# Batched attention: transposes of p and the attend for two quads at every other step

**Profile.** One profiled execution on the slowest core, in us unless ns is written; L12 is line 12 of the kernel. 1 busy time (PEld: TensorE's weight loads), 2 busy tenths in 40 slices (PEclk: granted clock), 3 DMA queues, 4 the chain that ended last, 5 costly groups with the idle time before them and its releaser, 6 DMA issues.

```text
span 988.7 us, 30537 instructions
## 1 busy us (share of the span) xinstructions
PE 969.8 (98%) x8452; PEld 825.5 (83%) x8452; DVE 824.4 (83%) x1797; ACT 837.0 (85%) x1796; POOL 778.9 (79%) x1031
## 2 busy tenths in 40 slices
PE   5999999999999999999999999999999999999996
PEld 4888888888888888888888888888888888888885
DVE  4888888888888888888888888888888888888885
ACT  3888888888888888888888888888888888888885
POOL 4888787787878788887878878787888878788783
PEclk9999999999999999999999999999999999999998
DMA  7787888888788888878888888888888788888854
GB/s 122 151 175 166 182 177 167 170 185 175 163 182 176 170 170 184 175 162 177 184 168 170 184 171 166 182 177 170 169 181 179 162 182 179 169 169 184 175 121 139
DMA packets 703058, 168.31 MB, mean 170 GB/s; under 512 B 538688, under 2 KB 703040, under 8 KB 703040
## 3 DMA queue, kind: packets, MB, share of 16 engines
q1 hardware_dynamic: 702752, 167.96, 81.4%
q10 hardware_dynamic: 288, 0.13, 0.0%
HBM read 67.37 MB, written 67.11 MB: 136 GB/s over the span
## 4 chain that ended last, share of the span: by engine, by line
PE 97%; DVE 1%; POOL 1%; DMA 0%; ACT 0%; issue 0%; SPq 0%; POOLq 0%; DVEq 0%; ACTq 0%
PE prod L231 18%; PE prod L227 18%; PE prod L228 18%; PE att_ps L255 15%; PE pt_ps L239 9%; PE t_ps L212 6%; PE t_ps L210 6%; PE t_ps L211 6%; POOL xt_lo L424 0%; DMA w_in<-in_L_rec_Wk_dram 0%; DMA v_swapped<-ev 0%; DVE xt L360 0%; POOL xt_hi L422 0%; ACT ev L297 0%; DVE mv_lo L344 0%
## 5 line engine op out<-in xcount | busy, mean ns | idle before, releaser
L424 POOL TENSOR_TENSOR xt_lo<-xt,xt_hi 128x512 fp32r<-128x512 f32 x256 | 332.1, 1297 | 20.5
L231 PE MATMUL prod<-mv_hi,xt_lo 128*128 128x384 f32 x1024 | 345.4, 337 | 0.0
L227 PE MATMUL prod<-mv_hi,xt_hi 128*128 128x384 f32 x1024 | 344.7, 337 | 0.5 <-ACT scores L307 0.5
L228 PE MATMUL prod<-mv_lo,xt_hi 128*128 128x384 f32 x1024 | 343.7, 336 | 0.0
L297 ACT COPY ev<-prod 128x512 f32<-128x512 f32 x512 | 300.0, 586 | 9.1 <-PE prod L231 2.0
L386 DVE TENSOR_TENSOR y_pre<-att_ps,ev 128x512 f32<-128x512 f32 x256 | 177.1, 692 | 134.0 <-PE att_ps L255 134.0
L431 POOL TENSOR_TENSOR shifted<-scores,row_max 128x256 f32<-128x256 f32 x256 | 157.0, 613 | 163.9 <-DVE row_max L364 163.9
L307 ACT COPY scores<-prod 64x256 f32<-64x256 f32 x512 | 187.8, 367 | 110.4 <-PE prod L231 104.2
L228 PEld LDWEIGHTS prod<-mv_lo,xt_hi 128*128 128x128 f32 x1024 | 192.7, 188 | 11.8
L227 PEld LDWEIGHTS prod<-mv_hi,xt_hi 128*128 128x128 f32 x1024 | 192.5, 188 | 11.9 <-issue 1.5
L231 PEld LDWEIGHTS prod<-mv_hi,xt_lo 128*128 128x128 f32 x1024 | 192.4, 188 | 0.0
(11 more groups left out here) (30 smaller groups left out, 978.3 us busy)
## 6 DMA issues: line engine op xcount, KB each, us to landing
x_in<-in_r_x_dram SPq DMA_DIRECT2D x512, 128.0 KB, 3.2
out_dram<-y_out SPq DMA_DIRECT2D x128, 512.0 KB, 3.3
v_swapped<-ev SPq DMA_DIRECT2D x256, 128.0 KB, 2.4
w_in<-in_L_rec_Wr_dram ACTq DMA_DIRECT2D x1, 64.0 KB, 2.0
w_in<-in_L_rec_Wq_dram SPq DMA_DIRECT2D x1, 64.0 KB, 2.2
w_in<-in_L_rec_Wv_dram ACTq DMA_DIRECT2D x1, 64.0 KB, 2.3
w_in<-in_L_rec_Wk_dram SPq DMA_DIRECT2D x1, 64.0 KB, 2.4
```

Of the source, the lines that this page charges most:

```text
L227: pe.matmul(o, xh, mv_hi[:, r % 2, t], start=True, stop=False)
L228: pe.matmul(o, xh, mv_lo[:, r % 2, t], start=False, stop=False)
L231: last = pe.matmul(o, xl, mv_hi[:, r % 2, t], start=False, stop=True)
L424: pool.tensor_tensor(xt_lo[:, r % XT_RING], xt[:, r % 2], xt_hi[:, r % XT_RING], ALU.subtract).then_inc(xt_lo_ready, 1)
```

**Old kernel.**

| | before |
|---|---|
| median of 3 runs | 990.5 us (990.4 to 991.35) |
| the profiled execution, its own time | 990.62 us |
| its span in the trace | 988.7 us |
| TensorE matmul (PE) busy | 969.8 us, 98% |
| TensorE weight load (PEld) busy | 825.5 us, 83% |
| VectorE (DVE) busy | 824.4 us, 83% |
| ScalarE (ACT) busy | 837.0 us, 85% |
| GpSimd (POOL) busy | 778.9 us, 79% |
| chain of waits that ended last, share of PE | 97% |
| granted TensorE clock, mean | 0.995 |

**Reference program.**

```python
q = jnp.einsum('bmd,de->bme', x, Wq)
k = jnp.einsum('bmd,de->bme', x, Wk)
v = jnp.einsum('bmd,de->bme', x, Wv)
r = jnp.einsum('bmd,de->bme', x, Wr)
scores = jnp.einsum('bme,bne->bmn', q, k)
alphas = jax.nn.softmax(scores, axis=2)
new_e = jnp.einsum('bmn,bne->bme', alphas, v)
return jax.nn.relu(r + new_e)
```

**Change tried.**

`transpose_p` and `attend` run only at even steps, for the two quads i-4 and i-3 together. The four transposes of two quads fill one whole PSUM bank (`pt_ps`, of which half was used before), VectorE copies that bank in one instruction of 512 columns at every other step, and the attend of two quads writes the two halves of each of the two `att_ps` banks. The residual is still added one quad at a time, now for quad i-4, and ScalarE rectifies quad i-5. `p_norm` has four buffers instead of two, and `p_t` twice its size.

```diff
--- before.py
+++ after.py
@@ -76,15 +77,15 @@
         row_sum = sb("row_sum", [P, 2, T, 1])
         row_inv = sb("row_inv", [P, 2, T, 1])
         warm = sb("warm", [P, 1])
-        p_norm = sb("p_norm", [P, 2, T, M])
-        p_t = sb("p_t", [P, 2, 2, P])
+        p_norm = sb("p_norm", [P, 4, T, M])
+        p_t = sb("p_t", [P, 2, C, 2, P])
         y_pre = sb("y_pre", [P, 2, 2, 2 * D])
         y_out = sb("y_out", [P, SLOTS, C, 2, 2, D])
 
         t_ps = ps("t_ps", [P, 512])
         prod = ps("prod", [P, T, 512])
         pt_ps = ps("pt_ps", [P, 512])
-        att_ps = ps("att_ps", [P, 2, 512])
+        att_ps = ps("att_ps", [P, 2, C, 2 * D])
 
         qk_loaded = sem("qk_loaded")
         rv_loaded = sem("rv_loaded")
@@ -211,7 +212,7 @@
                 pe.matmul(t_ps[:], g_lo[:], xh, start=False, stop=False)
                 pe.matmul(t_ps[:], g_hi[:], xl, start=False, stop=True).then_inc(t_ready, 1)
 
-            def product(j, k, r, pair):
+            def product(j, r, pair, attended=None):
                 if pair == 0:
                     pe.wait_ge(t_lo_ready, j + 1)
                     if not past(j, 2):
@@ -226,49 +227,55 @@
                     xl = xt_lo[:, r % XT_RING, t * P:(t + 1) * P]
                     pe.matmul(o, xh, mv_hi[:, r % 2, t], start=True, stop=False)
                     pe.matmul(o, xh, mv_lo[:, r % 2, t], start=False, stop=False)
-                    if t == T - 1 and exists(j - 3):
-                        await_attend(*at(j, k, r, -3))
+                    if t == T - 1 and attended:
+                        await_attend(*attended)
                     last = pe.matmul(o, xl, mv_hi[:, r % 2, t], start=False, stop=True)
                 last.then_inc(prod_ready, 1)
 
-            def transpose_p(j, r):
-                pe.wait_ge(p_ready, j + 1)
-                if past(j, 1):
-                    pe.wait_ge(pt_copied, j)
-                for h in range(2):
-                    last = pe.transpose(pt_ps[:, h * P:(h + 1) * P],
-                                        p_norm[:, r % 2, 2 * h:2 * h + 2].rearrange("p a b -> p (a b)"), ident[:])
+            def transpose_p(c, r):
+                pe.wait_ge(p_ready, c * C + C)
+                if past(c, 1):
+                    pe.wait_ge(pt_copied, c)
+                for q in range(C):
+                    for h in range(2):
+                        last = pe.transpose(pt_ps[:, (q * 2 + h) * P:(q * 2 + h + 1) * P],
+                                            p_norm[:, (r + q) % 4, 2 * h:2 * h + 2].rearrange("p a b -> p (a b)"),
+                                            ident[:])
                 last.then_inc(pt_ready, 1)
 
-            def await_attend(j, k, r):
-
-                pe.wait_ge(pt_copied, j + 1)
+            def await_attend(c, k, r):
+
+                pe.wait_ge(pt_copied, c + 1)
                 pe.wait_ge(v_moved[r // C], k * 32 + 32)
-                if past(j, 1):
-                    pe.wait_ge(y_added, j)
-
-            def attend(j, r):
-                for h in range(2):
-                    for e, b in ((0, 0), (1, 1), (0, 1), (1, 0)):
-                        half = slice(e * M, (e + 1) * M)
-                        v = ev[half, r % EV_RING, 1, e, h] if e == b else v_swapped[half, r % EV_RING, h]
-                        last = pe.matmul(att_ps[b * M:(b + 1) * M, e, h * D:(h + 1) * D],
-                                         p_t[half, r % 2, h, b * M:(b + 1) * M], v, start=True, stop=True)
-                        if h == 1:
-                            last.then_inc(att_ready, 1)
+                if past(c, 1):
+                    pe.wait_ge(y_added, c * C)
+
+            def attend(r):
+                for q in range(C):
+                    for h in range(2):
+                        for e, b in ((0, 0), (1, 1), (0, 1), (1, 0)):
+                            half, n = slice(e * M, (e + 1) * M), (r + q) % EV_RING
+                            v = ev[half, n, 1, e, h] if e == b else v_swapped[half, n, h]
+                            last = pe.matmul(att_ps[b * M:(b + 1) * M, e, q, h * D:(h + 1) * D],
+                                             p_t[half, r // C % 2, q, h, b * M:(b + 1) * M], v, start=True, stop=True)
+                            if q == 1 and h == 1:
+                                last.then_inc(att_ready, 1)
 
             def step(i, k, r):
-                if exists(i - 3):
-                    transpose_p(i - 3, (r - 3) % U)
+                j, kj, rj = at(i, k, r, -4)
+                c = kj * SLOTS + rj // C
+                attended = r % C == 0 and exists(j)
+                if attended:
+                    transpose_p(c, rj)
                 if exists(i + 1):
                     project_t(i + 1, (r + 1) % U)
                 if exists(i):
-                    product(i, k, r, 0)
-                    product(i, k, r, 1)
-                elif exists(i - 3):
-                    await_attend(*at(i, k, r, -3))
-                if exists(i - 3):
-                    attend(i - 3, (r - 3) % U)
+                    product(i, r, 0)
+                    product(i, r, 1, (c, kj, rj) if attended else None)
+                elif attended:
+                    await_attend(c, kj, rj)
+                if attended:
+                    attend(rj)
 
             run(pe, step, -1, QUADS + 3)
 
@@ -322,8 +329,8 @@
             def step(i, k, r):
                 if exists(i + 1):
                     round_t(i + 1, (r + 1) % U)
-                if exists(i - 4):
-                    rectify(*at(i, k, r, -4))
+                if exists(i - 5):
+                    rectify(*at(i, k, r, -5))
                 if exists(i):
                     copy_prod(i, r, 0)
                     copy_scores(i, r)
@@ -331,7 +338,7 @@
                 if exists(i - 1):
                     exponentials(i - 1, (r - 1) % U)
 
-            run(act, step, -1, QUADS + 4)
+            run(act, step, -1, QUADS + 5)
 
         @block.vector
         def _(dve):
@@ -373,23 +380,25 @@
                     dve.wait_ge(p_ready, j - 1)
                 dve.reciprocal(row_inv[:, r % 2], row_sum[:, r % 2]).then_inc(inv_ready, 1)
 
-            def copy_pt(j, r):
-                dve.wait_ge(pt_ready, j + 1)
-                if past(j, 2):
-                    dve.wait_ge(att_ready, j * 4 - 4)
-                dve.tensor_copy(p_t[:, r % 2].rearrange("p h m -> p (h m)"), pt_ps[:, 0:2 * P]).then_inc(pt_copied, 1)
-
-            def add_residual(j, r):
-                dve.wait_ge(att_ready, j * 4 + 4)
+            def copy_pt(c, r):
+                dve.wait_ge(pt_ready, c + 1)
+                if past(c, 2):
+                    dve.wait_ge(att_ready, c * 4 - 4)
+                dve.tensor_copy(p_t[:, r // C % 2].rearrange("p q h m -> p (q h m)"), pt_ps[:]).then_inc(pt_copied, 1)
+
+            def add_residual(j, c, r):
+                dve.wait_ge(att_ready, c * 4 + 4)
                 if past(j, 2):
                     dve.wait_ge(y_ready, j - 1)
-                dve.tensor_tensor(y_pre[:, r % 2], att_ps[:, :, 0:2 * D],
+                dve.tensor_tensor(y_pre[:, r % 2], att_ps[:, :, r % C],
                                   ev[:, r % EV_RING, 0].rearrange("p e h d -> p e (h d)"), ALU.add)\
                    .then_inc(y_added, 1)
 
             def step(i, k, r):
-                if exists(i - 3):
-                    copy_pt(i - 3, (r - 3) % U)
+                j, kj, rj = at(i, k, r, -4)
+                c = kj * SLOTS + rj // C
+                if r % C == 0 and exists(j):
+                    copy_pt(c, rj)
                 if exists(i - 2):
                     sums(i - 2, (r - 2) % U)
                     inverses(i - 2, (r - 2) % U)
@@ -399,10 +408,10 @@
                     transpose_x(*at(i, k, r, 3))
                 if exists(i - 1):
                     maximum(i - 1, (r - 1) % U)
-                if exists(i - 3):
-                    add_residual(i - 3, (r - 3) % U)
-
-            run(dve, step, -3, QUADS + 3)
+                if exists(j):
+                    add_residual(j, c, rj)
+
+            run(dve, step, -3, QUADS + 4)
 
         @block.gpsimd
         def _(pool):
@@ -431,16 +440,16 @@
                 pool.tensor_tensor(shifted[:, r % 2], scores[:, r % 2],
                                    row_max[:, r % 2].broadcast_to([P, T, M]), ALU.subtract).then_inc(shift_ready, 1)
 
-            def normalise(j, r):
+            def normalise(j, k, r):
                 pool.wait_ge(inv_ready, j + 1)
-                if past(j, 2):
-                    pool.wait_ge(pt_ready, j - 1)
-                pool.tensor_tensor(p_norm[:, r % 2], probs[:, r % 2],
+                if past(j, 4):
+                    pool.wait_ge(pt_ready, k * SLOTS + r // C - 1)
+                pool.tensor_tensor(p_norm[:, r % 4], probs[:, r % 2],
                                    row_inv[:, r % 2].broadcast_to([P, T, M]), ALU.mult).then_inc(p_ready, 1)
 
             def step(i, k, r):
                 if exists(i - 2):
```

(2 more changed lines are left out.)

**Forecast.** TensorE was taken to bound the kernel, busy 98% of the span; 0.33 us of seam saved less 0.10 added, 0.23 us times 128 pairs, gives 29 us less, 961.5 us; with small waits 963 us, range 953 to 979.

**Effect.** Run time went down by 1.6%.

| | before | after |
|---|---|---|
| median | 990.87 us (990.4 to 991.35, 4 runs) | 975.52 us (974.96 to 975.83, 4 runs) |
| ratio | | 0.9843, 95% interval 0.9829 to 0.9856 |
| span of the profiled execution | 988.7 us | 973.8 us |
| PE busy | 969.8 us, 98% | 948.5 us, 97% |
| PEld, DVE, ACT, POOL busy | 825.5, 824.4, 837.0, 778.9 us | 827.3, 794.1, 826.5, 778.3 us |

The account below looks back on a forecast made before the run.

Parts of the forecast that it names:

- the way in: Product's end to attend: takes 0.25 us, of which 0.14 us is seam, paid once in two steps after the change.
- the way out: Attend to transposes: takes 0.22 us, of which 0.11 us is seam, paid once in two steps after the change.
- the short gap: Between two products: four transposes and a projection fill about 1.27 us, just enough against 1.10 us held by ScalarE's scores copy.
- small waits: In the short steps: lift the forecast from the sum's 961.5 us to 963 us.
- Product to transposes: New seam where transposes follow a product directly, put at 0.10 us by the other seams.
- four transposes: Batched transposes of two quads between two products, put at about 0.40 us, from 0.20 us for two.
- Attend to projection: Projection right behind an attend: no seam counted; the only seam added was product to transposes.
- a seam of 0.08 us between transposes and projection: Transposes to projection: 0.08 us estimated, part of 0.33 us of seam per step, to be paid once in two steps.
- 0.23 us per pair: Net saving per pair of steps: 0.33 us of seam saved less 0.10 us for the added seam.
- The way to 1004 us: Short step: ScalarE late, scores copied 0.5 us later, gap 1.60 us, 0.33 us lost per pair, 42 us in all.

**Why the prediction was right in its direction and range, and where its steps missed.**

The prediction was 963 us with a range of 953 to 979; measured were 975.5. Faster was right, and the gain was 15.4 us where 27.5 were forecast, so the size was off by nearly half of it.

**The main cause.** TensorE bounds the kernel, and going into and out of the attend on 64x64 quarters costs time in which no new matmul starts: before the change 0.14 us on the way in (0.25 us from the product's end to the second group, less one group of 0.11) and 0.11 us on the way out (0.22 less 0.11). The change pays that once for two quads, and keeps the scores copy out of the way because the batched transposes fill the short gap. With two steps more of lag and twice the buffers for p_norm, where TensorE waits for nothing but the scores copy, a pair of steps took 7.29 us and the kernel 964.2 us; with the same batched transposes but the attend back to one quad per step it took 7.57 us and 998.5 us. That is 0.28 us per pair and 34 us for batching the attend, when the transposes are batched too (the second kernel had the change's own lag, but an attend stood before its transposes and they did not wait).

The weight loads show where the time lies. Weight loads of TensorE in the changed kernel, at the way in and at the way out:

```profile
504.88 0.14 PEld L259 LDWEIGHTS att_ps<-ev,p_t 64*64 64x64 f32 x2 [0.25 <-issue]
...
505.91 0.19 PEld L211 LDWEIGHTS t_ps<-xt_hi,g_hi 128*128 128x128 f32 x1 [0.17 <-issue]
```

Inside a product or a projection a load starts with the matmul before its own, 0.17 to 0.23 us ahead; at these two points it starts only with its own matmul, 0.25 and 0.17 us after the loads before it ended. No semaphore wait stands between the last matmul of a product and the attend. By the Trainium skill, TensorEngine Tiling (Array Packing), section Tiling Modes, a change of tiling mode, not of tile, drains the engine. The trace agrees: the holes stand where the shape changes from 128x128 to 64x64 and back, and inside the attend, which changes quarters only, the groups keep their 0.11 us. That a drain is what fills the holes is not shown here. The runs changed shape and data type (fp32r to fp32) together on the way in, so they do not tell which of the two costs how much there; on the way from attend to transposes both sides are fp32 and the 0.11 us are paid all the same.

**Missed: p_norm would be there.** The prediction asked only whether ScalarE's scores copy fits the short gap. The forecast had 1.5 us above its sum for small waits and named none of them. Before, the attend of another quad stood between the product and the transposes, 0.60 us in which GpSimd's p_norm could come late unseen. One step of the kernel before shows how near it was:

```profile
501.42 0.62 POOL L438 TENSOR_TENSOR p_norm<-probs,row_inv 128x256 f32<-128x256 f32 x1
```

It was done at 502.04, just as the product ended; the transposes, behind the attend, started at 502.73. All waits for p_norm came to 3.0 us before the change and to 34.1 us, in 97 places, after it. Now the transposes follow a product directly and the pair of steps is shorter. Product to transposes took 2.18 us on average and up to 2.37, against 2.09 when p_norm is ready, and four transposes took 0.40 instead of 0.35. Two steps more of lag took both away and 11.3 us with them (975.5 to 964.2). This is the term that separates 963 from 975.5, and it was not in the sum.

**Mis-sized, and cancelling: two seams.** Product to transposes was put at 0.10 us; without the wait it is 0. Attend to projection was put at 0; it is 0.11 (0.80 against 0.69 us for a projection behind a product). Of this, 0.09 us is paid behind transposes too (0.78 us), where both sides are 128x128: the prediction took a seam of 0.08 us between transposes and projection as saved once per pair, but every projection that does not follow a product pays about as much, and after the change there are as many of those as before. Two smaller terms cancel as well: four transposes took 0.35 us and not 0.40, and the product behind the short gap took 2.23 us instead of 2.19. So that 0.23 us per pair came out as measured with the extra lag (7.52 to 7.29 us) is luck.

**Right, with less room than forecast: the floor of the short gap.** From a product's end to the next product's start at least 1.10 us pass, because prod has one set of banks and ScalarE must copy the scores. The prediction put 1.27 us of work there, just enough. Without the wait for p_norm the work is 1.14 us, 0.04 above the floor; with the wait the gap is 1.28 us on average. With two transposes and a projection in it the product came after 1.10 us, in the kernel that batched only the attend (986.9 us); with a projection alone it came after 1.10 us again, and the kernel took 1011.2 us although TensorE had one seam less. So the transposes, which save nothing by being batched (998.5 us, slower than before by 0.8%), are worth 11 us next to the batched attend: 986.9 to 975.5. The way to 1004 us that the prediction feared, scores copied 0.5 us later because ScalarE also rectifies, did not come: the floor was 1.10 us in both kernels, in steps in which ScalarE rectifies.

**Missed, small: the tail.** One step more of lag made the time from the last product's start to the end 17.3 us instead of 15.3. The sum multiplied by 128 pairs and had no term for it.

**What to carry to other kernels.**

Where TensorE is busy throughout, measure each change from one kind of matmul to another by the distance between starts across it, also where the tile shape stays the same, count how often each kind of change occurs before and after, and batch the work whose changes are dear. Then check each gap the batching leaves uneven: the average engine load says nothing about a short step, and both the floor of the shortest gap (here 1.10 us) and every producer that used to be covered by the work moved away (here p_norm) must be laid against it. More lag with deeper buffers is cheap against a late producer: here two steps more made the tail 19.0 us instead of 17.3, and the kernel 11 us faster in all.

**What the runs showed of the hardware that I had not expected.**

After a wait for the scores copy the product's first two starts are 0.25 to 0.26 us apart instead of 0.17, both in the kernel that batched only the attend (986.9 us) and in the one with the transposes moved out of the short gap (1011.2 us), so such a wait costs about 0.08 us beyond its own length. The start of the first weight load tells this in advance: from it to the second matmul's start it is 0.28 us in this product (503.74 to 504.02), and also in the kernel with two steps more of lag, where the first matmul itself was hardly held (501.85 to 502.13). For a projection of the changed kernel it is 0.34 us behind an attend (505.91 to 506.25) and 0.35 behind transposes (524.14 to 524.49), whose own loads last until 524.18. In these runs a load that comes late costs time at the second matmul, with or without a change of shape. The first load of the product that waited:

```profile
503.74 0.19 PEld L228 LDWEIGHTS prod<-mv_hi,xt_hi 128*128 128x128 f32 x1 [0.65 <-issue]
```

And a busy PE can hide a wait: the changed kernel's matmul row shows 97% busy while 0.28 us (523.48 to 523.76) passed without a new matmul in a slow pair, beyond the product's usual pace; the weight loads' waits, 30.4 us for p_norm, showed it.
